# Two-layer attention and expert kernel: how K and Q rows and the softmax shift reach their stacks, and a new order of steps

**Profiler page.** One profiled execution on the slowest core, in us unless ns is written; L12 is line 12 of the kernel. 1 busy time (PEld: TensorE's weight loads), 2 busy tenths in 40 slices (PEclk: granted clock), 3 DMA queues, 4 the chain that ended last, 5 costly groups with the idle time before them and its releaser, 6 DMA issues.

```text
span 250.4 us, 5086 instructions
## 1 busy us (share of the span) xinstructions
PE 228.8 (91%) x1764; PEld 148.8 (59%) x1764; DVE 163.6 (65%) x478; ACT 145.0 (58%) x333; POOL 58.5 (23%) x111
## 2 busy tenths in 40 slices
PE   2899899999999999999999998698999989699994
PEld 1524446634444699997799874333344435698993
DVE  5566667679975141244663567869899945988764
ACT  1623533679899654852744354446599986453651
POOL 6638828970002000010540002700000111201000
PEclk9999967979999999999999999759799999999998
DMA  6416346502306000000033000123000066000000
GB/s 181 118 44 175 79 119 190 150 0 76 96 9 168 3 0 3 0 3 3 9 74 90 20 0 5 30 67 92 3 2 3 3 171 165 4 0 0 24 1 22
DMA packets 19193, 13.77 MB, mean 55 GB/s; under 512 B 2992, under 2 KB 17376, under 8 KB 19072
## 3 DMA queue, kind: packets, MB, share of 16 engines
q1 hardware_dynamic: 18304, 13.28, 19.9%
q10 hardware_dynamic: 608, 0.13, 0.3%
q0 software_dynamic: 256, 0.04, 0.1%
HBM read 11.14 MB, written 2.23 MB: 53 GB/s over the span
## 4 chain that ended last, share of the span: by engine, by line
PE 71%; DVE 11%; ACT 7%; SPq 3%; issue 3%; POOL 3%; DMA 2%; DVEq 0%; ACTq 0%; POOLq 0%
PE SB L1557 11%; PE OB L1492 10%; PE SA L1571 5%; PE SA L1436 5%; PE SB L1475 5%; PE OB L1571 5%; PE SB L1603 5%; DVE mx L1099 4%; PE SA L1614 4%; PE SB L1469 3%; ACT prob L839 3%; PE SA L1432 2%; PE X L1386 2%; SPq L532 1%; PE OB L1614 1%
## 5 line engine op out<-in xcount | busy, mean ns | idle before, releaser
L1099 DVE TENSOR_REDUCE mx<-SA 128x1 bf16<-128x512 f32 x128 | 80.6, 684 | 15.1 <-PE SA L1436 9.6
L839 ACT ACTIVATE prob<-SB 128x512 f32<-128x512 f32 x128 | 68.6, 602 | 18.9 <-PE SB L1475 11.8
L900 ACT ACTIVATE prob<-SB,b1T 128x256 f32<-128x256 f32 x64 | 26.6, 471 | 27.2 <-PE SB L1557 27.2
L1492 PE MATMUL OB<-prob,V 128*32 128x256 f32 x512 | 39.6, 414 | 0.1
L1557 PE MATMUL SB<-hT,w1s 128*128 128x256 f32 x128 | 33.4, 386 | 0.1
L1436 PE MATMUL SA<-K,Q 64*128 64x512 bf16 x112 | 27.3, 420 | 2.5 <-DVE mx L1099 1.2
L1475 PE MATMUL SB<-Q,K 64*128 64x256 bf16 x224 | 26.9, 289 | 2.2 <-ACT prob L839 2.2
L664 POOL TENSOR_SCALAR vareps<-mv 128x2 f32<-128x2 f32 x10 | 1.9, 190 | 96.9 <-DVE mv L991 96.7
L1557 PEld LDWEIGHTS SB<-hT,w1s 128*128 128x128 f32 x128 | 22.1, 190 | 3.8 <-ACT prob L900 1.2
L1492 PEld LDWEIGHTS OB<-prob,V 128*32 128x32 f32 x512 | 13.0, 114 | 14.9 <-issue 8.8
L911 ACT ACTIVATE prob<-SB,e1T 128x256 f32<-128x256 f32 x32 | 14.7, 471 | 11.4 <-PE SB L1603 10.5
(11 more groups left out here) (243 smaller groups left out, 308.9 us busy)
## 6 DMA issues: line engine op xcount, KB each, us to landing
w1s<-in_L_ffn_w_dram SPq DMA_DIRECT2D x8, 256.0 KB, 2.9
w2s<-in_L_ffn_w_dram SPq DMA_DIRECT2D x8, 256.0 KB, 3.3
K<-k_dram SPq DMA_DIRECT2D x18, 64.0 KB, 2.3
Q<-q_dram SPq DMA_DIRECT2D x18, 64.0 KB, 2.2
e1w<-in_L_ffn_eW_dram SPq DMA_DIRECT2D x1, 960.0 KB, 5.5
e2w<-in_L_ffn_eW_dram SPq DMA_DIRECT2D x1, 960.0 KB, 7.0
q_dram<-qp SPq DMA_DIRECT2D x12, 64.0 KB, 1.5
k_dram<-kp SPq DMA_DIRECT2D x6, 128.0 KB, 2.0
```

Source lines behind the costliest of these rows:

```text
L839: act.activation(prob[:, g % 2, 2 * (i % 2) + a, 2 * u:2 * u + 2, :].rearrange("p k q -> p (k q)"), SB[n % 3][:, :], ACT.Exp).then_inc(s_e ...
L900: last = act.activation(hid[:, n % 2, c, :], SB[q][:, (c % 2) * NQ:(c % 2 + 1) * NQ], ACT.Gelu, bias=b1T[:, e * FC + c:e * FC + c + 1])
L1099: dve.tensor_reduce(mx[:, g % 2, r, at:at + 1], SA[SCORE_BANK[n]][:, :], AX, ALU.max).then_inc(s_sa_max, 1)
L1492: last = pe.matmul(OB[32 * j:32 * j + 32, 0:NQ], V[n][:, b, kt, first:first + 32], prob[:, gg % 2, j, kt, :], start=(kt == 0), stop=(kt == ...
```

**Old kernel.**

| | us |
|---|---|
| median of 2 runs | 258.95 |
| lowest, highest | 254.54, 263.36 |
| the profiled execution's own time | 252.22 |
| its span in the trace | 250.4 |
| TensorE (PE) busy | 228.8 (91%) |
| VectorE (DVE) busy | 163.6 (65%) |
| ScalarE (ACT) busy | 145.0 (58%) |
| GpSimd (POOL) busy | 58.5 (23%) |

**Reference program.**

```python
x = x + L0_xattn(layernorm(x), ctx, ctx)      # softmax(q k^T / sqrt(8)) v, with biases
x = x + L0_ffn(layernorm(x))                  # 8 experts 128-512-128, gelu, top 1; all computed, one picked
x = x + L1_xattn(layernorm(x), ctx)           # 16 query heads, 8 key heads; bit_linear projections
x = x + L1_ffn(layernorm(x))                  # 15 experts 128-128-128 plus a shared one, relu, top 3

def bit_linear(x, w):
    xn = x * rsqrt(mean(x * x) + 1e-6)
    scale = 127.0 / maximum(max(abs(xn)), 1e-5)
    xq = clip(round(xn * scale), -128, 127) / scale
    s = 1.0 / maximum(mean(abs(w)), 1e-5)
    return xq @ (clip(round(w * s), -1, 1) / s).T
```

**Modification.**

- The parts of K and Q no longer go to DRAM. Each part is copied by a transfer straight from its tile in SBUF into its rows of the stack; the steps `kstack` and `qstack` are gone.
- For the two early groups the maxima go to a padded tile `mxp`, and `max_rows` computes the projection of Q again into PSUM and adds the negated maxima there with two more matmuls; ScalarE or VectorE then writes `Qp` with its bias. The transfer of `nmp` into `Qp` is gone. `Kp` and `Qp` lie in other tiles.
- The split of K and Q of the first batch is done by ScalarE and VectorE, no longer by GpSimd.
- Each of the rows of ones and of the later shifts is written by one transfer where there were two.
- The norm of the second layer's queries (`q1`) folds the mean square into the variance; that of `o1` has one pass less.
- The output is stored in halves of a batch. The steps stand in a new order; among the new steps are `spin` and `warm` (one matmul on zeros) and `gelu_table` (one Gelu on one column).

```diff
-ON_GPSIMD = [('kproj', 0, 0), ('qproj', 0, 0), ('kproj', 0, 1), ('qproj', 0, 1), ('kproj', 1, 0), ('kproj', 1, 1),
-    ('zeros', 1, 0), ('zeros', 1, 1), ('zeros', 0, 1)]
+ON_GPSIMD = [('kproj', 0, 1), ('qproj', 0, 1), ('kproj', 1, 0), ('kproj', 1, 1), ('zeros', 1, 0), ('zeros', 1, 1),
+    ('zeros', 0, 1)]
...
-BETWEEN = [('end0', 1), ('kproj', 1, 1), ('scores', 9, 1), ('stats', 'q1', 1), ('scores', 9, 2)]
+BETWEEN = [('stats', 'q1', 1)]
...
 IN_EXPERTS01 = {
...
-    (6, 1): [('max_rows', 8), ('gate_exp0', 1), ('scores', 9, 0)],
-    (7, 1): [('bias0', 1)],
+    (6, 0): [('scores', 9, 0)],
+    (6, 1): [('max_rows', 8), ('scores', 9, 1)],
+    (7, 0): [('gate_exp0', 1), ('kproj', 1, 1), ('scores', 9, 2)],
+    (7, 1): [('bias0', 1), ('warm', 1), ('end0', 1), ('scores', 9, 3)],
...
-            def write_part(parts, part, dram, written):
-
-                sp.dma_start(dram[part].rearrange("e s c -> (e s) c"), parts[:, part, :]).then_inc(written[part], 16)
+            def stack_part(parts, part, rows, dst, done):
+
+                for row in rows[part]:
+                    sp.dma_start(dst[row:P:8, :, :], parts[:, part, :]).then_inc(done, 16)
...
-                elif kind == "max_rows":
+                elif kind == "max_rows" and step[1] >= EARLY:
                     n, b, g = split_group(step[1])
                     sp.wait_ge(*xread(*step))
-                    if step[1] < EARLY:
-                        sp.dma_start(Qp[DH:P:PAD, g, :], nmp[:, g, :]).then_inc(s_shift[step[1] % 2], 16)
-                        continue
...
                 elif kind == "max_rows":
                     g = step[1]
+                    if g < EARLY:
+                        fill(step)
+                        pe.matmul(xbank(step)[:, 0:NQ], wpad[:, 1, g, :], hT[:, 0, :], start=True, stop=False)
+                        pe.wait_ge(s_sa_max, 8 * (g + 1))
...
+                        for r in range(R):
+                            last = pe.matmul(xbank(step)[:, r * P:(r + 1) * P], mxp[:, g, r, :], negident[:, :],
+                                             start=False, stop=(r == R - 1))
+                        last.then_inc(xfull(step)[0], 1)
+                        continue
...
                 elif kind == "norm":
                     _, stage, b = step
                     src = stage_in[stage]
+                    if stage == "q1":
+
+
+                        dve.wait_ge(s_stats, nth("stats", stage, b))
+                        for r in range(R):
+                            last = dve.tensor_scalar(hn[:, b, r, :], src[:, b, r, :], mv[:, b, r, 0:1], None, ALU.subtract)
+                        last.then_inc(s_norm, 1)
```

More of the change, by code:

```diff
@@ L33 @@
 MARK = 3.0e38
[L38 to L39 removed]
+K_ROWS = ((0, 1, 2), (3, 4), (5,))
+Q_ROWS = ((0, 3, 5), (1, 4), (2,))
+PRODUCTS = 6
 SHIFT_ROW = 6
@@ L53, in shift_at @@
 def shift_at(g):
-    return sum(16 if h < EARLY else 32 for h in range(g % 2, g + 1, 2))
+    return 16 * sum(h >= EARLY for h in range(g % 2, g + 1, 2))
 def value_head(layer, s):
@@ new lines @@
+    (-2, 0): [('turn', 'q0', 0)],
+    (-2, 1): [('pkproj', 0), ('keys_ones', 0, 1), ('pqproj', 0), ('load_expert', 4), ('norm', 'q0', 1),
+        ('scores', 0, 0), ('ctx_measure',), ('pkproj', 1), ('scores', 0, 1), ('kproj', 0, 0)],
+    (-2, 3): [('vproj', 0, 0), ('scores', 0, 2), ('turn', 'q0', 1), ('ctx_turn', 1)],
+    (-1, 0): [('pqproj', 1)],
+    (-1, 3): [('scores', 0, 3), ('load_bo',), ('vproj', 0, 1), ('load_expert', 6), ('scores', 1, 0), ('qproj', 0, 0),
+        ('max_rows', 0), ('scores', 1, 1)],
@@ new lines @@
+    (1, 1): [('scores', 3, 2), ('zeros', 1, 0), ('residual',)],
+    (1, 2): [('ctx_quant',), ('values', 0, 3), ('scores', 3, 3)],
+    (1, 3): [('scores', 4, 0), ('values', 1, 0)],
+    (2, 0): [('scores', 4, 1), ('values', 1, 1), ('max_rows', 3)],
+    (2, 1): [('scores', 4, 2), ('values', 1, 2)],
+    (2, 2): [('scores', 4, 3), ('values', 1, 3)],
+    (2, 3): [('scores', 5, 0), ('values', 2, 0)],
+    (3, 0): [('scores', 5, 1), ('max_rows', 4), ('values', 2, 1)],
+    (3, 1): [('scores', 5, 2), ('values', 2, 2)],
@@ L123 @@
+    (6, 1): [('values', 5, 2), ('values', 5, 3), ('load_expert', 1)],
     (6, 2): [('out_proj', 0, 0)],
[L124 to L130, removed]
+    (6, 3): [('stats', 'f0', 0), ('spin',), ('values', 6, 0)],
@@ L131 @@
+    (7, 0): [('values', 6, 1), ('wg_turn',)],
+    (7, 1): [('values', 6, 2), ('load_small', 3), ('values', 6, 3)],
+    (7, 2): [('norm', 'f0', 0), ('w1_measure',)],
+    (8, 0): [('values', 7, 0), ('turn', 'f0', 0), ('w1_quant',)],
+    (8, 1): [('values', 7, 1)],
+    (8, 2): [('values', 7, 2), ('values', 7, 3), ('red0', 0)],
 }
 IN_EXPERTS00 = {
-    (-1, 1): [('load_expert', 7), ('load_expert', 3), ('logits0', 0), ('out_turn', 0, 1, 0), ('out_turn', 0, 1, 1)],
-    (3, 1): [('gate_exp0', 0), ('att_turn', 0, 1)],
@@ L135 @@
[L135 to L138, removed]
+    (-1, 0): [('out_turn', 0, 1, 0), ('logits0', 0)],
+    (-1, 1): [('out_turn', 0, 1, 1)],
+    (0, 1): [('gate_exp0', 0)],
+    (1, 0): [('att_turn', 0, 1)],
+    (3, 0): [('out_proj', 0, 1), ('stats', 'f0', 1)],
+    (4, 1): [('norm', 'f0', 1)],
+    (6, 1): [('w1_turn',), ('turn', 'f0', 1)],
+    (7, 1): [('bias0', 0), ('red0', 1)],
@@ L187 @@
-    (16, 1): [('out_turn', 1, 1, 1)],
-    (16, 3): [('pick1', 0), ('stats', 'o1', 1)],
+    (8, 0): [('vproj', 1, 0), ('scores', 10, 0)],
+    (8, 1): [('max_rows', 9), ('scores', 10, 1)],
+    (8, 3): [('values', 8, 0), ('norm', 'q1', 1), ('values', 8, 1), ('quant', 'q1', 1)],
+    (9, 0): [('scores', 10, 2)],
+    (9, 1): [('turn', 'q1', 1), ('scores', 10, 3)],
+    (9, 2): [('scores', 11, 0), ('qproj', 1, 1), ('values', 8, 2), ('values', 8, 3)],
+    (9, 3): [('max_rows', 10), ('scores', 11, 1), ('values', 9, 0), ('scores', 11, 2), ('values', 9, 1),
+        ('scores', 11, 3), ('vproj', 1, 1), ('scores', 12, 0)],
@@ new lines @@
+    (10, 0): [('values', 9, 2), ('max_rows', 11), ('values', 9, 3)],
+    (10, 1): [('scores', 12, 1)],
+    (10, 2): [('scores', 12, 2), ('values', 10, 0)],
+    (10, 3): [('scores', 12, 3), ('values', 10, 1)],
+    (11, 0): [('scores', 13, 0), ('max_rows', 12)],
+    (11, 1): [('scores', 13, 1), ('values', 10, 2)],
+    (11, 2): [('scores', 13, 2)],
+    (11, 3): [('scores', 13, 3), ('values', 10, 3)],
+    (12, 0): [('scores', 14, 0), ('values', 11, 0), ('max_rows', 13)],
+    (12, 1): [('scores', 14, 1), ('values', 11, 1), ('values', 11, 2)],
@@ new lines @@
+    (12, 2): [('scores', 14, 2), ('values', 11, 3)],
+    (12, 3): [('scores', 14, 3), ('values', 12, 0), ('scores', 15, 0), ('out_turn', 1, 0, 0)],
+    (13, 0): [('scores', 15, 1), ('values', 12, 1)],
+    (13, 1): [('max_rows', 14), ('scores', 15, 2)],
+    (13, 2): [('out_turn', 1, 0, 1), ('stats', 'o1', 0)],
+    (13, 3): [('values', 12, 2), ('values', 12, 3), ('scores', 15, 3)],
+    (14, 1): [('values', 13, 0), ('max_rows', 15), ('norm', 'o1', 0), ('quant', 'o1', 0), ('values', 13, 1),
+        ('values', 13, 2), ('values', 13, 3)],
@@ L189 @@
+    (14, 3): [('values', 14, 0)],
+    (15, 0): [('values', 14, 1), ('values', 14, 2), ('att_turn', 1, 0)],
+    (15, 1): [('values', 14, 3), ('out_proj', 1, 0)],
+    (15, 3): [('values', 15, 0), ('values', 15, 1), ('stats', 'f1', 0), ('norm', 'f1', 0), ('values', 15, 2)],
+    (16, 1): [('turn', 'f1', 0), ('values', 15, 3)],
+    (16, 2): [('logits1', 0), ('pick1', 0), ('out_turn', 1, 1, 0), ('out_turn', 1, 1, 1), ('stats', 'o1', 1)],
 }
@@ L191 @@
     1: [('norm', 'o1', 1)],
[L192 to L197, removed]
+    4: [('quant', 'o1', 1)],
+    8: [('att_turn', 1, 1)],
+    10: [('load_routed',), ('out_proj', 1, 1), ('stats', 'f1', 1)],
+    13: [('norm', 'f1', 1), ('bias1', 0), ('turn', 'f1', 1)],
 }
@@ L302 @@
                   for n in range(2) for b in range(B)}
+WARM = [_s for _s in SCHEDULE if _s[0] == "warm"]
+AFTER_WARM = next(_s for _s in SCHEDULE if _s[0] not in ("warm", "spin"))
 ORDER = {}
@@ L442, in transformer @@
         cwT = sb("cwT", [E1 + 1, NQ])
-        k_dram = [[nc.dram_tensor(f"k_dram{n}{b}", [3, 2 * DH, 8 // (n + 1), NK], BF16, kind="Internal").ap() for b in range(B)]
-                  for n in range(2)]
-        q_dram = [[nc.dram_tensor(f"q_dram{n}{b}", [3, 2 * DH, 8, NQ], BF16, kind="Internal").ap() for b in range(B)]
-                  for n in range(2)]
         SA = [stack.enter_context(nc.psum_tensor(f"SA{n}", [P, 512], F32)) for n in range(3)]
@@ L476, in transformer @@
         s_kp, s_qp = ([[sem(f"s_{x}p{n}{b}") for b in range(B)] for n in range(2)] for x in "kq")
-        s_kwr = [[[sem(f"s_kwr{n}{b}{part}") for part in range(3)] for b in range(B)] for n in range(2)]
-        s_qwr = [[[sem(f"s_qwr{n}{b}{part}") for part in range(3)] for b in range(B)] for n in range(2)]
-        s_kst = [[[sem(f"s_kst{n}{b}{part}") for part in range(1)] for b in range(B)] for n in range(2)]
-        s_qst = [[sem(f"s_qst{n}{b}") for b in range(B)] for n in range(2)]
```

(74 more changed lines are left out.)

235 lines of the change are left out of this document (92 added, 143 removed).

**Effect.** The kernel now needs 1.8% less time.

The changed kernel takes 246.25 us in the median (245.58 to 258.74, 11 runs) where the kernel before takes 253.31 us (248.30 to 266.29, 10 runs). Some launches of either kernel take 1.5% and more above its fastest one; the comparison uses only the others and gives a ratio of 0.9817, 95% interval 0.9761 to 0.9873: 1.8% faster, and whether it is 2% stays open. The profiled execution took 245.58 us, its span is 243.6 us (250.4 before), and the mean granted clock of TensorE rose from 0.949 to 0.986.

The account below looks back on a forecast made before the run. No single bound: TensorE bounds both expert stages and most of the first attention, so gains lie where it waits. 252.2 - 3 (start) - 3 (passage) - 1 (clock) = 245.2, forecast 245 us, range 236 to 254.

Parts of the forecast that it names:

- The first term: Start: shift added in PSUM and parts sent straight to the stack remove both trips from a 6.7 us wait; 3 us.
- The strongest way to be slower: New order: extra VectorE splits and stack transfers sharing a queue hold up groups 2 to 5; 258 us, slower given 0.10.
- The second term: Passage into second attention: K projection moved into the experts' loop, extra mean-square pass gone, norm not kept waiting; 3 us.
- The third term: Passage into second attention: TensorE idles less and may be spared the half-clock stretch; 1 us counted of some 4 us.

**Why the prediction was right.**

The prediction of 245 us (236 to 254) started at the profiled 252.2 us and took off 3 us at the start, 3 us in the passage into the second attention and 1 us for TensorE's clock. The changed kernel took 246.25 us, 0.982 of the kernel before. Of the outcomes it weighed, it gave 0.66 to faster by over 2% and 0.24 to within 2%; the measured 1.8% (1.3 to 2.4) is the second. The time was right, and in part by luck: two terms were too large, one was too small and one was missing, and these errors nearly cancel.

| | predicted, us | read from the traces, us |
|---|---|---|
| start, at equal clock | 3 | about 2.3 |
| passage and second attention, at equal clock | 3 | about 2.2 |
| TensorE's clock | 1 | about 3.4 (1.2 and 2.2) |
| experts | none | -1.3 |
| together | 7 | 6.6 (profiled executions 6.6 apart) |

**What caused the gain.** Two places became shorter, the first attention by 3.5 us (82.4 to 78.9) and the second by 4.4 us (64.2 to 59.8); the experts between them became 1.3 us longer (66.0 to 67.3). The main cause is that TensorE waits less in these two places, directly (about 2.3 and 2.2 us) and through the full rate that it then keeps (about 1.2 and 2.2 us). The division rests on two comparisons. For the second attention, a variant of the changed kernel that differs from it only in the first attention ran the stretch at the granted clock of the kernel before, 0.89, and took 62.0 us, against 64.2 before and 59.8 at full clock. For the first, TensorE's gaps at the start were filled in both kernels with matmuls that nobody reads; their first attentions then ended at 79.0 and 76.7 us, 2.3 apart, at nearly equal clocks. Each figure comes from single profiled executions, and one program repeated the second attention only to 0.6 us (59.8 and 60.4).

**The first term, 3 us at the start for two transfer trips.** The size was near, the reason was not. The first scores already started 2.1 us earlier (14.30 to 12.19), before shift or stack are needed: small matmuls on biases, 1.86 us of TensorE at its low rate, became one quarter as many and moved into idle time, a saving that the sum did not have (read from the traces, not tried alone). The first exponential then came only 1.7 us earlier (28.0 to 26.3), the scores of group 2 only 0.7 us (31.45 to 30.77), since they now wait for the Q stack in place of the K stack. The rest is TensorE's rate: full from 12.2 in place of 13.6 us, and at half clock for 6.8 in place of 10.2 us before the attention ended. The trips matter for the order that was chosen: with only the early shift sent by a transfer again the changed kernel took 254.2 us and its first exponential came 5.8 us later, and with only the stacks through DRAM again it took 263.7 us (its profiled launch also began at the low rate), since all these transfers stand in one queue and a shift waits there behind six other issues. The new order with the old transfers and norms took 272.1 us, 8.3% more than the kernel before. So the order needs the direct transfers. Whether they need the order was not settled: with the old order back in the changed kernel the start ran at the low rate up to 50 us. The strongest way to be slower that the prediction named, an order whose queue holds it up, was real for the shift, and the shift added in PSUM kept it away.

**The second term, 3 us in the passage, because a K split on GpSimd keeps the next norm waiting.** The size was near (2.2 us at equal clock), by luck, since the mechanism was wrong. With only that projection moved in the old kernel, the kernel took 259.9 us, 1.014 of before (0.995 to 1.033), and the first exponentials of groups 8 and 9 stayed 12.0 us apart (13.1 before, 6.4 in the changed kernel): the step that turns group 9's maxima into rows still waited for the norm and the copy of V on VectorE. With that projection alone put back in the changed kernel, they were 8.5 us apart. With the whole old order back, but the changed transfers and norms kept, the way from the first attention's end to the first Relu took 126.5 us (130.2 before, 127.1 in the changed kernel). What shortened this part is thus mainly among the transfers and norms; the place of the projection gave the old kernel about 1.3 us in the second attention (an estimate, the clock taken off) and cost it 1.7 in the experts. The stacks sent directly seem to do most. In the old kernel with its gaps filled TensorE waited 2.65 us there for the Q stack's read from DRAM; in the changed kernel with its gaps filled it was idle for 0.9 us at the same scores and took 60.4 us for the second attention in place of 63.1. With the stacks alone through DRAM again the changed kernel took 63.5 us there at a granted clock of 0.95. What the norm that no longer needs a result of GpSimd is worth was not tried alone.

**The third term, 1 us for the clock.** It was too small. The same program in the second attention took 59.8 us at a granted clock of 1.00 and 62.0 us at 0.89, so 2.2 us there, and about 1.2 us more came at the start, where the sum had none. How much the rate matters at the start shows in two executions of the same instructions there: the kernel before ended its first attention at 82.4 us, and a variant of it whose program differs only later, with TensorE at the low rate up to about 55 us, at 94.9 us.

**What was left out.** The sum had no term for the experts' loop. The projection and the scores moved into it cost 1.3 us there, since TensorE has no idle time in it (65.39 of 66.00 us busy); moved alone into the old kernel they cost 1.7 us. Over all compared runs the gain is 1.8%, 4.6 us of 251 (a ratio of 0.9817): the execution that the sum started from, 252.2 us, was itself slower than the runs that count, and half clock was part of it.

The Trainium skill, in "TensorE: Matmul & The Clock Gate", section "What's actually happening", says that the slow clock is the default state and that activity releases it. These runs agree on the default state: early matmuls took 1136 ns in an execution where it lasted and 640 ns in one where it had ended. Activity did not release it at once: in the execution where it lasted to about 55 us, TensorE was busy for 20.00 of the 20 us from 20 to 40 us. The same page, in "HAM oscillation — how this bites in real kernels", advises to restructure so that TensorE has no long idle gaps. Filling the gaps helped here (the old kernel then took 246.4 to 249.8 us, and 251.7 us at the least without), but the gaps ahead of the falls were short, 1.08 to 2.25 us.

**What to carry to other kernels.**

Before a chain of trips is shortened, fill TensorE's idle time at the start and at the passages with matmuls that nobody reads, and time that: it is a few lines, here it brought the old kernel to 247.9 us where the change of the whole order reached 246.3, and it shows how much of a gap's price is the clock behind it. An order of steps fits only the transfers it was made for, so change both together, and look first at what stands ahead of a short transfer in its queue. Once a gap is filled, look at which transfer is waited for next: here it was a stack's trip through DRAM, 2.65 us. Work moved into a loop whose engine is 99% busy is not hidden there; put it into the sum. Look at the head of the chain too: here the first scores came 2.1 us earlier, ahead of every trip that was removed, where 1.86 us of small matmuls on biases had stood.

**What the runs showed of the hardware.**

- The granted clock in the record does not show the low rate in which a launch begins: stretches printed with 1.00 had matmuls of 1136 ns that took 640 ns in another execution of the same instructions. The duration of a known matmul tells it, the clock column does not.
- How long that first low rate lasts differs between executions whose instructions are the same up to there: to 13.6 us in the kernel before and to about 55 us in the old kernel with its passage moved, which made the first attention 12.5 us longer. In the second of these TensorE was busy in all of the stretch from 20 to 40 us.
- With matmuls on TensorE from 1.5 us on, the low rate had ended by 5.7 us in the old kernel (it came back at 9.1 us for 3.4 us); with matmuls from 1.04 us on in the changed kernel it ended only at about 10 us. The four runs of the filled old kernel lay within 3.4 us of each other, where the kernel before spread over 14.5 us (251.68 to 266.23, 14 runs) on the same chip.
- The granted clock fell after gaps as short as 1.08 us (before, at 33.7 us), 1.44 us (after, at 32.5 us) and 2.25 us (before, at 159.9 us), for 6.8, 6.8 and 10.2 us. A fall at 158.6 us, in the kernel with the shift sent by a transfer, had a gap of only 0.55 us shortly before it, and in the changed kernel the same gap had none behind it; what decides between the two stayed open.
